# Convolution by Toeplitz matmuls on Trainium2: another order of the contraction index, four window buffers, and other queues for stores and loads

## The edit

The contraction index of the 112 partitions is now column * 8 + row (14 columns times 8 rows, 7 rows used) in place of row * 16 + column. A v load of one image row therefore writes partitions p, p + 8, ..., p + 104 instead of 14 neighbours. Each block of 32 partitions of T now covers 4 columns times 8 rows, so that the windows of A start 4 floats apart instead of 54 and are 745 floats long instead of 596. VectorE reads them with a stride of 27 floats innermost. A has four buffers, laid over one place that later holds xt. SyncE issues the A load of chunk n + 4 once the transposes of chunk n are done, and behind it the v loads; ScalarE issues the y store of a chunk after its four copies. The first four A loads and the first xt load move too: the former to where xt was loaded first, the latter behind the last transposes.

```diff
@@ -52,15 +52,17 @@
 A_ROW = 768
 CC = 16
 CHUNKS = D // CC
+AR = 4
 VC = P
 V_PIECES = 6
 FIRST_PIECES = (0, 20, 40, 58, IMAGES)
 MORE_PIECES = (0, 22, 43, IMAGES)
 TROWS = ROWS_HALF + SIDE
-PAD = 16
-VP = ROWS_HALF * PAD
+PAD = ROWS_HALF + 1
+VP = SIDE * PAD
 HALF_SIDE = SIDE // 2
-WINDOW = (TROWS + 1) * REL + 2
+COLS = 32 // PAD
+WINDOW = (TROWS + PAD - 2) * REL + SIDE - 2 + COLS
 GT = 4
 GROUPS = -(-TILES // GT)
 LN1_EPS, LN2_EPS, RMS_EPS = 1e-6, 1e-5, 1e-6
@@ -452,11 +454,10 @@
                 src = d["L0_conv_Wu"].rearrange("(k p) n -> p k n", p=P)[:, half * EC // 2:(half + 1) * EC // 2, :]
                 sp.dma_start(wu_stage, src).then_inc(wu_staged, 16)
 
-            def first_xt():
+            def first_A():
                 sp.wait_ge(wu_lo, WU_PARTS)
-                for s in range(2):
-                    sp.wait_ge(xt_stored[s], 16 * (GT // 2))
-                load_xt(sp, env, 0, GT)
+                for i in range(AR):
+                    load_A(sp, env, i, i)
 
 
 
@@ -470,13 +471,11 @@
                 at = before_pair(i)
                 more_pairs(sp, load, done, at)
                 first_v(i)
-                more_pairs(sp, load, at, at + 2)
-                load_A(sp, env, i, i)
-                more_pairs(sp, load, at + 2, at + WU_AFTER)
+                more_pairs(sp, load, at, at + WU_AFTER)
                 first_wu(i)
                 done = at + WU_AFTER
             more_pairs(sp, load, done, done + 6)
-            first_xt()
+            first_A()
             more_pairs(sp, load, done + 6, before_pair(2))
             first_v(2)
             more_pairs(sp, load, before_pair(2), PAIRS)
@@ -660,14 +659,14 @@
     for p in range(ROWS_HALF):
         row = (kh * ROWS_HALF + p) * SIDE
         src = env.v_dram[bass.ds(2 * j + s, 1), row:row + SIDE, b0:b1, :].rearrange("o q b c -> (o q) b c")
-        q.dma_start(env.v[s][p * PAD:p * PAD + SIDE, kh, b0:b1, :], src).then_inc(env.v_loaded[s], 16)
+        q.dma_start(env.v[s][p:p + (SIDE - 1) * PAD + 1:PAD, kh, b0:b1, :], src).then_inc(env.v_loaded[s], 16)
 
 
 def load_A(sp, env, n, par):
 
     rows = env.a_dram.rearrange("(n c) k f -> n (c k) f", c=CC)
     for b in range(4):
-        at = 2 * b * REL
+        at = COLS * b
         src = rows[bass.ds(n, 1), :, at:at + WINDOW].rearrange("o r f -> (o r) f")
         sp.dma_start(env.A[par][b * 2 * CC:(b + 1) * 2 * CC, :], src).then_inc(env.A_loaded[par], 16)
 
...
@@ -711,22 +710,19 @@
 
         @block.sync
         def _(sp):
-            def store_y(n, par):
-                for h in range(2):
-                    dst = env.y_dram.rearrange("(n h q) (b p) -> n h b q p", h=2, q=HQ, p=POS)[bass.ds(n, 1), h]
-                    sp.dma_start(dst.rearrange("o b q p -> (o b) q p"), y[par][h * IMAGES:(h + 1) * IMAGES]).then_inc(y_stored[par], 16)
-
             def chunk(j, s, tt, first, last):
                 n = 2 * TPV * j + TPV * s + tt
-                if not (first and n < 2):
-                    sp.wait_ge(y_out, BANKS * (n - 1))
-                    store_y(n - 2, tt % 2)
-                if 1 <= tt < 1 + V_PIECES:
+                if not (last and s == 1 and tt >= TPV - AR):
+                    sp.wait_ge(T_ready, n + 1)
+                    load_A(sp, env, n + AR, tt % AR)
+                if 1 <= tt < 1 + V_PIECES and not (s == 1 and last):
+                    if not first or s:
+                        sp.wait_ge(bank_ready, BANKS * (n - 1))
+                    elif tt == 1:
+                        sp.wait_ge(v1_cleared, V_PIECES)
                     if s == 0:
-                        if first:
-                            sp.wait_ge(v1_cleared, tt)
                         load_v(sp, env, j, 1, *PIECES[tt - 1])
-                    elif not last:
+                    else:
                         load_v(sp, env, j + 1, 0, *PIECES[tt - 1])
 
             for s in range(2):
@@ -739,23 +735,20 @@
             for s in range(2):
                 for tt in range(TPV):
                     chunk(VCH // 2 - 1, s, tt, False, True)
-            for n in (CHUNKS - 2, CHUNKS - 1):
-                sp.wait_ge(y_out, BANKS * (n + 1))
-                store_y(n, n % 2)
-            for s in range(2):
-                sp.wait_ge(y_stored[s], 16 * CHUNKS)
+            sp.wait_ge(T_ready, CHUNKS)
+            load_xt(sp, env, 0, GT)
 
         @block.vector
         def _(dve):
             def chunk(j, s, tt, first):
                 n = 2 * TPV * j + TPV * s + tt
                 par = tt % 2
-                dve.wait_ge(A_loaded[par], BLOCKS * 16 * (TPV * j + TPV // 2 * s + tt // 2 + 1))
+                dve.wait_ge(A_loaded[tt % AR], BLOCKS * 16 * (2 * TPV // AR * j + TPV // AR * s + tt // AR + 1))
                 if not (first and n < 2):
                     dve.wait_ge(bank_ready, BANKS * (n - 1))
                 turned = T[par].rearrange("q c (r j k) -> q r j c k", r=TROWS, k=2)
                 for jj in range(HALF_SIDE):
-                    windows = bass.AP(A[par], 2 * jj, [[WINDOW, P], [REL, TROWS], [REL, 2], [1, PAD]])
+                    windows = bass.AP(env.xt_place, tt % AR * WINDOW + 2 * jj, [[env.xt_place.shape[1], P], [REL, TROWS], [1, COLS], [REL, PAD]])
                     tr = nc.vector.transpose(turned[:, :, jj], windows)
                 tr.then_inc(T_ready, 1)
 
@@ -800,29 +793,32 @@
 
         @block.scalar
         def _(act):
-            def chunk(j, s, tt, first, last):
+            def store_y(n, par):
+                for h in range(2):
+                    dst = env.y_dram.rearrange("(n h q) (b p) -> n h b q p", h=2, q=HQ, p=POS)[bass.ds(n, 1), h]
+                    act.dma_start(dst.rearrange("o b q p -> (o b) q p"), y[par][h * IMAGES:(h + 1) * IMAGES]).then_inc(y_stored[par], 16)
+
+            def chunk(j, s, tt, first):
                 n = 2 * TPV * j + TPV * s + tt
                 par = tt % 2
                 if not (first and n < 2):
                     act.wait_ge(y_stored[par], 32 * (TPV * j + TPV // 2 * s + tt // 2))
-                if not (last and s == 1 and tt >= TPV - 2):
-                    act.wait_ge(T_ready, n + 1)
-                    load_A(act, env, n + 2, par)
                 for qq in range(BANKS):
                     act.wait_ge(bank_ready, BANKS * n + qq + 1)
                     nc.scalar.copy(y[par][:, 2 * qq:2 * qq + 2, ::-1],
                                    ps[par * BANKS + qq][:, 0:2 * POS].rearrange("p (q n) -> p q n", q=2)).then_inc(y_out, 1)
+                act.wait_ge(y_out, BANKS * (n + 1))
+                store_y(n, par)
 
             for s in range(2):
                 for tt in range(TPV):
-                    chunk(0, s, tt, True, False)
-            with act.Fori(1, VCH // 2 - 1) as j:
+                    chunk(0, s, tt, True)
+            with act.Fori(1, VCH // 2) as j:
                 for s in range(2):
                     for tt in range(TPV):
-                        chunk(j, s, tt, False, False)
+                        chunk(j, s, tt, False)
             for s in range(2):
-                for tt in range(TPV):
-                    chunk(VCH // 2 - 1, s, tt, False, True)
+                act.wait_ge(y_stored[s], 16 * CHUNKS)
 
 
 def groups(nc, d, env):
@@ -852,7 +848,7 @@
         llh, lll = sb("llh", [P, LC, GP], F32R), sb("lll", [P, LC, GP], F32R)
         hf = sb("hf", [P, 2, GP])
         hh, hl = sb("hh", [P, HR, GP], F32R), sb("hl", [P, HR, GP], F32R)
-        lln = sb("lln", [P, 2, LL])
+        lln = env.xt_place[:, GT * E:GT * E + 2 * LL].rearrange("p (t c) -> p t c", c=LL)
         stat, mv, var, rstd = (sb(n, sh) for n, sh in (("stat", [P, GT, 6]), ("mv", [P, GT, 2]), ("var", [P, GT]), ("rstd", [P, GT])))
         acc = [psum(f"acc{i}") for i in range(GT)]
         work = [psum(f"work{i}") for i in range(2)]
@@ -1304,7 +1300,7 @@
     with ExitStack() as ctx:
         sem = lambda n: ctx.enter_context(nc.semaphore(n))
         env.a_stored, env.w1_stored = sem("a_stored"), sem("w1_stored")
-        env.v_loaded, env.A_loaded = ([sem(f"{n}_loaded{i}") for i in range(2)] for n in ("v", "A"))
+        env.v_loaded, env.A_loaded = ([sem(f"{n}_loaded{i}") for i in range(k)] for n, k in (("v", 2), ("A", AR)))
         env.xt_loaded = sem("xt_loaded")
         env.xA_loaded = [sem(f"xA_loaded{i}") for i in range(2)]
         parts = lambda n, s, **side: [ctx.enter_context(nc.sbuf_tensor(f"{n}_{part}", s, F32R, **side)) for part in ("hi", "lo")]
@@ -1322,10 +1318,11 @@
                 env.wv = [second.enter_context(nc.sbuf_tensor(n, [P, EC, D], F32R)) for n in ("wv_hi", "wv_lo")]
                 env.xA = [second.enter_context(nc.sbuf_tensor(f"xA{i}", [P, E], F32)) for i in range(2)]
                 rel_mlp(nc, d, env)
-                env.xt = ctx.enter_context(nc.sbuf_tensor("xt", [P, GT, E], F32, side="right"))
+                env.xt_place = ctx.enter_context(nc.sbuf_tensor("xt", [P, max(GT * E, AR * WINDOW)], F32, side="right"))
```

(5 more changed lines are left out.)

## The computation

```python
u = jax.nn.silu(x @ Wu + bu)                      # x is the layer-normed input
v = jax.nn.silu(x @ Wv + bv)
v = v.reshape(B, n, m, NUM_HEADS, hd).transpose(0, 3, 1, 2, 4)
...
a = r.reshape(2 * n - 1, 2 * m - 1, NUM_HEADS, hd).transpose(2, 0, 1, 3)   # r: a small MLP over positions
a = a * (GAMMA ** dist)[None, :, :, None]
...                                               # t: a, wrapped into 2n x 2m
xf = jnp.fft.rfft2(v, s=(2 * n, 2 * m), axes=(2, 3))
tf = jnp.fft.rfft2(t, s=(2 * n, 2 * m), axes=(1, 2))
y = jnp.fft.irfft2(xf * tf[None], s=(2 * n, 2 * m), axes=(2, 3))[:, :, :n, :m, :]
y = y.transpose(0, 2, 3, 1, 4).reshape(B, n, m, d1)
return u * y @ Wo + bo
```

## Where the time went without the edit

| | before |
|---|---|
| median of 3 runs, us | 3094.24 (3091.0 to 3100.99) |
| profiled execution, us | 3090.3, its span 3088.5 |
| TensorE's granted clock, mean | 0.963 |
| PE / DVE / ACT busy, us of the span | 2849.5 / 1947.8 / 993.4 |
| DMA moved | 385.18 MB, mean 125 GB/s |
| T<-A transposes (VectorE), in all | 346.6 us busy, 188.2 us idle before them |
| matmuls of the convolution, first to last | 796.6 to 1319.1 us |

### Its profile

The page is one execution under the profiler, slowest core; times in us unless marked ns, Lnnn a source line. Parts: engine busy times, 40 slices in busy tenths (PEclk is TensorE's granted clock), DMA queues, the critical chain, the costliest instruction groups (busy, mean ns, idle before and its releaser), DMA issues.

```text
span 3088.5 us, 50401 instructions
## 1 busy us (share of the span) xinstructions
PE 2849.5 (92%) x17050; PEld 2429.0 (79%) x17050; DVE 1947.8 (63%) x3798; ACT 993.4 (32%) x1901; POOL 346.5 (11%) x303
## 2 busy tenths in 40 slices
PE   8999999999677777879999999999999999999998
PEld 6778877777566666758888888888888888888888
DVE  3466555565566566756667766666667766666674
ACT  5233333333122222233333333333333333343333
POOL 3021011010100000001111111111111111111110
PEclk9999999999888988889999999999999999999997
DMA  3366766767789999751222122122222122111120
GB/s 129 145 158 172 183 189 173 202 186 185 179 224 228 226 228 229 189 190 55 91 85 69 68 92 71 68 68 68 78 95 71 68 77 86 68 68 68 68 69 21
DMA packets 290296, 385.18 MB, mean 125 GB/s; under 512 B 24290, under 2 KB 194018, under 8 KB 284719
## 3 DMA queue, kind: packets, MB, share of 16 engines
q1 hardware_dynamic: 173434, 313.49, 33.8%
q10 hardware_dynamic: 116756, 70.33, 9.8%
HBM read 221.20 MB, written 162.53 MB: 124 GB/s over the span
## 4 chain that ended last, share of the span: by engine, by line
PE 40%; DVE 11%; issue 3%; POOL 1%; ACT 1%; DMA 1%; DVEq 0%; ACTq 0%; POOLq 0%
PE work L1002 20%; PE acc L1002 11%; PE ffn L1002 9%; DVE zh L1239 3%; DVE u L1236 2%; DVE s L1185 2%; DVE r L1181 2%; POOL s L971 1%; DVE zl L1241 1%; ACT u L1123 1%; PE ffn L1027 0%; DMA x<-w_scratch 0%; DVE r L1187 0%; DMA x<-in_fc_wT 0%; DMA x<-in_L_conv_Wo 0%
## 5 line engine op out<-in xcount | busy, mean ns | idle before, releaser
L759 DVE STREAM_TRANSPOSE T<-A 128x672 f32<-128x672 f32 x448 | 346.6, 842 | 188.2 <-DMA A<-rel_kernel 160.0
L1123 ACT ACTIVATE u<-work,bu 128x512 f32<-128x512 f32 (+1 forms) x200 | 136.1, 681 | 842.8 <-PE work L1002 840.4
L1271 DVE TENSOR_TENSOR hl<-hf,hh 128x256 fp32r<-128x256 f32 (+1 forms) x400 | 168.2, 421 | 326.2 <-ACT hh L1143 326.2
L1002 PE MATMUL work<-xth,wu_hi 128*128 128x512 f32 (+1 forms) x800 | 313.8, 392 | 13.1 <-DVE xtl L1168 13.1
L1002 PE MATMUL acc<-wo_hi,zh 128*128 128x512 f32 x784 | 314.0, 401 | 11.6 <-DVE zl L1241 11.6
L599 PE MATMUL psVA<-wv_hi,xthA 128*128 128x512 f32 x784 | 321.0, 409 | 0.0
L599 PE MATMUL psVA<-wv_lo,xthA 128*128 128x512 f32 x784 | 312.9, 399 | 0.0
L1002 PE MATMUL work<-xth,wu_lo 128*128 128x512 f32 (+1 forms) x800 | 312.9, 391 | 0.0
L1002 PE MATMUL work<-xtl,wu_hi 128*128 128x512 f32 (+1 forms) x800 | 312.8, 391 | 0.0
L599 PE MATMUL psVA<-wv_hi,xtlA 128*128 128x512 f32 x784 | 312.4, 398 | 0.0
L1002 PE MATMUL acc<-wo_hi,zl 128*128 128x512 f32 x784 | 310.2, 396 | 0.0
(11 more groups left out here) (133 smaller groups left out, 5700.5 us busy)
## 6 DMA issues: line engine op xcount, KB each, us to landing
y_scratch<-yB SPq DMA_DIRECT2D x128, 392.0 KB, 7.0
y<-y_scratch SPq DMA_DIRECT2D x192, 256.0 KB, 5.1
xA<-in_x SPq DMA_DIRECT2D x98, 256.0 KB, 3.3
xt_scratch<-xtA SPq DMA_DIRECT2D x98, 256.0 KB, 3.4
xt<-xt_scratch SPq DMA_DIRECT2D x24, 1024.0 KB, 7.0
x<-in_x SPq DMA_DIRECT2D x24, 1024.0 KB, 5.0
out<-r SPq DMA_DIRECT2D x24, 1024.0 KB, 5.0
A<-rel_kernel ACTq DMA_DIRECT2D x248, 74.5 KB, 5.7
```

Source lines behind the costliest of these rows:

```text
L759: tr = nc.vector.transpose(turned[:, :, jj], windows)
L1002: mm = nc.tensor.matmul(out, a[p], b[q], start=(first and i == 0), stop=(last and i == 2))
L1123: nc.scalar.activation(u[:, m % 2, 0:n], work[m % 2][:, 0:n], ACT.Silu, bias=bu[:, m:m + 1]).then_inc(u_ready, 1)
L1271: nc.vector.tensor_tensor(hl[:, m % HR, 0:pairs], hf[:, m % 2, 0:pairs], hh[:, m % HR, 0:pairs].bitcast(F32), ALU.subtract).then_inc(hl_re ...
```

## Measured

Change in run time: +3.4%.

The changed kernel takes 3203.82 us (median of 4 runs, 3202.78 to 3204.85) against 3097.61 us for the kernel before (4 runs, the three of the table above and one more). The ratio is 1.0345, with a 95% interval of 1.0324 to 1.0366: 106 us slower. The profiled execution took 3203.63 us, its span is 3201.8 us against 3088.5.

What follows compares the result with a forecast made beforehand. It saw no engine filling the convolution: a ring of waits (DVE for A, PE for DVE), with DMA throughput behind. Buffers 20 us plus spread v rows 20 us made 40 off 3094: 3054 us, 8 in 10 within 3015 to 3090.

Steps and rivals of the forecast that it cites:

- engine work stays: In the convolution: seven transposes and 64 PE instructions per chunk keep their cost, PE's 5.7 us where no v loads run.
- 20 us for four A buffers: In the convolution: DMA filled to 0.97 at 260 GB/s per full share, 2.5 us less per eight chunks, 20 us.
- the step on the wait: In the convolution: four A buffers give A two chunks more to arrive, so DVE's 160.0 us wait should nearly go.
- the step from there to 20 us: With the wait gone the DMA fills: eight chunks take 63 us instead of 65, 2.5 us less, times eight.
- the spread of the v rows as a gain of 20 us or more: v loads in the convolution: every eighth partition may raise the DMA rate, 40 us in all, half counted, 20 us.
- a rise from 270 to 340 GB/s: v loads' rate at full share, from an estimated 270: 6.4 MB would take 5 us less per eight chunks.
- one way to a slower kernel, 3114 us: DMA rate stays, A's 4.9 MB more cost 20 us at 250 GB/s, late v loads delay PE; slower had 0.10.
- The xt load behind the last transpose: At the convolution's end: the moved xt load is covered by the last chunk and its stores, within some us.

## Looking back

### Why the prediction was wrong

The main cause of the measured outcome is the way in which VectorE reads A. **Undoing the read alone in the changed kernel brought it from 3203.8 to 3144.9 us, and doing it alone in the kernel before took that from 3097.8 to 3216.4 us.** With the column as the slow part of the contraction index, each transpose reads with a stride of 27 floats innermost. The 672 elements take 1507 ns (median) in place of 837. VectorE is busy with them for 606.7 us in place of 346.6, which is 9.5 us per chunk instead of 5.4 (transposes that follow one another overlap in the records, so this is less than seven times 1507 ns). The convolution, 522.8 us before, could not be shorter than these 606.7 us and took 620.8 us.

**What failed first: "engine work stays".** The forecast of 3054 us took the seven transposes to cost what they had cost, since their number and size were the same. No row bore on a read with another innermost stride; it was an assumption, and it had no rival with a price. The question was worth asking, since the stage could bear little: 346.6 us of transposes in 523 us turn into the bound of the stage once they take 1.5 times as long, and they took 1.75 times as long (606.7 / 346.6). When seven forms of the read were put side by side, runs of 4 floats or more and a stride of 2 floats took 0.84 to 0.86 us, a stride of 3 took 1.13, one of 4 took 1.44 and one of 27 took 1.39. These durations fit a count of the reads in a row that fall within the same 16 bytes (4 floats): with two or more the read is free, and with one it costs 0.8 to 1.0 ns more per element ((1385 - 837) / 672 in the kernel with seven forms, (1507 - 837) / 672 in the changed one). With a stride of 3 floats half of the reads share their 16 bytes with a neighbour, and 1128 ns is half way between 837 and 1436. The Trainium skill, "SBUF — State Buffer", in the box on cachelines within "Door 1: The DMA port swizzle", says that SBUF has lines of 16 bytes and that a full rate needs at least two hits per line; by that rule the strided read had to be slow, and the seven durations agree with it at every stride. The one read that a run of 4 leaves alone when it starts off a 16-byte boundary did not show (836 ns), so how the chip counts is not settled.

**What failed too: 20 us for four A buffers.** The forecast let VectorE's wait for A nearly go, and made 20 us of it by setting the DMA engines at 0.97 of the time and 260 GB/s per full share, that is 252 GB/s. The wait did go, from 160.0 us to none, but mostly by luck: with the strided read alone, and two A buffers as before, it was already down to 33.3 us; a chunk of slow transposes gives the next load longer to land. What four buffers do by themselves was seen with fast reads, neighbouring v rows and A loads as narrow as before, so with the buffers, the new queues and the new first loads alone: the wait for A came to 17.3 us, and the kernel took 3102.6 us, a ratio of 1.0006 (0.9985 to 1.0027) to the kernel before. So the step on the wait was right, and the step from there to 20 us was wrong. The DMA engines were already as full as they got (0.92 of the time at 232 GB/s before, 0.93 at 230 here), and the waiting moved: ScalarE waited 246.0 us for the stores of y to land, where it had waited 13.3, and y still had two buffers. Whether the DMA engines or the two y buffers are the limit there is not shown, since no kernel with more y buffers was run.

**What failed as well: the spread of the v rows as a gain of 20 us or more.** The forecast counted 20 us for it, by a higher DMA rate, and put nothing on the issue of the loads. Its price was on SyncE's queue. The issue of a load of 14 partitions that lie 8 apart takes SyncE 784 ns, that of 14 neighbours 383. Together with the four A loads per chunk that the change moved to the same queue, and with fast reads, SyncE needed 12.4 us for the loads of a chunk and TensorE 5.5 us for its matmuls, so TensorE stood 25 to 30 us at each change of the v buffer, in the stretch looked at with the DMA engines half empty for the last 18 of 28 us. The medians alone would give 7.2 us (7 x 0.784 + 4 x 0.42). While the DMA engines were at 0.81 to 0.93 the loads took longer to issue than their median, and why is not shown. The kernel with fast reads and the rest of the change went from 3144.9 to 3098.1 us when ScalarE issued A again, and to 3118.1 when the v rows lay together again and A was left to SyncE. TensorE's waits for v had come to 186 us there, and only 47 us went with them when ScalarE issued A, as other waits took their place (115.0 us of TensorE for ScalarE). In the changed kernel itself the slow transposes (9.5 us per chunk) cover nearly all of it: only 33 us of waits for v show.

**The rate itself** rose little once the queues kept up. With fast reads and wide A loads, it was 238 GB/s in all with spread rows and A issued by ScalarE, 230 with neighbouring rows and A issued by SyncE, and 232 in the kernel before. The forecast had thought a rise from 270 to 340 GB/s possible for the v loads and counted half of it. No row gave the 270, and no run shows the rate of the v loads by itself. The share of busy DMA engines was a poor scale for it: it read 279 GB/s per full share when the engines were at 0.77 (215 / 0.77), and 259 when they were at 0.92 (238 / 0.92), in two kernels with the same bytes. Packets of the same mean size, 1.45 KB, took 84 ns of an engine's time in the first and 89 in the second. So a stretch at a share of 0.2, which gave the 340, says little about one at 0.98.

**The wider A windows.** The forecast named one way to a slower kernel, 3114 us: the rate stays, and the 4.9 MB more of A are paid in full with 20 us. They do cost about that: with fast reads and neighbouring v rows the wide loads gave a ratio of 1.0066 and the narrow ones 1.0006. That kernel with wide loads, 3118 us, is close to those 3114 us too, but the measured kernel was slower for another reason.

**The start** of the convolution was not in the sum. Its first matmul comes 12.8 us later: 5.3 us because the last fourteen v loads take 11.13 us to issue instead of 5.88, some 4 us because the first chunk's transposes are slow, and the rest because the stage before ended some 3.5 us later in this trace. The xt load behind the last transpose was covered, as forecast: the stages after the convolution took 2.5 us more in all.

Left open: how the 27 us that spread rows cost split between issue and order, since both A loads and v loads then wait behind one another in SyncE's queue. Open too is whether spread rows can be had with fast reads and right values. The kernels with both compute something else, because with columns as the slow part of the index neighbouring partitions of T need elements of A that lie 27 floats apart. Neither was tried.

### What to carry to other kernels

When a change permutes an index, write down the innermost stride of every engine's read before and after, and count how many neighbouring reads share 16 bytes: a stride of 2 floats was free here, one of 4 or 27 floats made a transpose 1.65 to 1.8 times as long. An operation with the same shape is not the same operation, and its price under the new pattern belongs into the sum or among the rivals. When loads move to another queue, add up the issue times of that queue per step and set them against the step of the fastest engine. Take them from a stretch in which the DMA engines are busy: medians gave 7.2 us here where 12.4 passed. A deeper buffer can take a wait away and still gain nothing: with four buffers of A in place of two, 160.0 us of waiting became 17.3, and the ratio of the times was 1.0006.

### What the runs showed of the hardware that was not expected

- The issue of one load on SyncE's queue took 784 ns into 14 partitions 8 apart and 383 ns into 14 neighbours (medians of 182), with the same bytes and number of rows.
- Transposes of 672 floats per partition: 836 to 857 ns for innermost runs of 16, 8 or 4 and for a stride of 2 floats; 1128 ns for 3; 1436 for 4; 1385 for 27. The rise fits the number of neighbouring reads per 16 bytes, and not the stride as such: 27 floats cost no more than 4.
- A DMA issue on SyncE's queue took longer while the DMA engines were busy: loads into neighbours 0.72 us in the mean from 866 to 1250 us against the median of 383 ns, spread ones 1.13 against 784 ns.
- The throughput per full share of the DMA engines is no constant: 279 GB/s at a share of 0.77, 259 at 0.92, for the same mix of transfers.
